# An MLP's layer norm moved behind its first matmul in a fused attention, MLP and FFN kernel

**Trace summary.** One profiled execution on the slowest core, in us unless ns is written; L12 is line 12 of the kernel. 1 busy time (PEld: TensorE's weight loads), 2 busy tenths in 40 slices (PEclk: granted clock), 3 DMA queues, 4 the chain that ended last, 5 costly groups with the idle time before them and its releaser, 6 DMA issues.

```text
span 96.2 us, 2559 instructions; the slowest of 8 cores (95.7 to 96.2 us)
## 1 busy us (share of the span) xinstructions
PE 88.9 (92%) x966; PEld 69.6 (72%) x966; DVE 70.3 (73%) x166; ACT 68.2 (71%) x126; POOL 57.5 (60%) x71
## 2 busy tenths in 40 slices
PE   3999898999999999999999999999989899999940
PEld 1345537777796897897897989899968247989930
DVE  2378598978768589789789889968773945749171
ACT  0447877999899779779787988799787506881600
POOL 6098699875949979969959999640040320800040
PEclk9999999999999999999999999999999999999999
DMA  0976618999799920000000000000000000000001
GB/s 12 251 189 76 253 26 273 263 307 258 260 412 424 395 100 0 7 0 0 3 7 0 7 0 0 0 7 0 7 0 0 0 0 0 3 0 10 0 7 55
DMA packets 3350, 8.69 MB, mean 90 GB/s; under 512 B 638, under 2 KB 1544, under 8 KB 3336
## 3 DMA queue, kind: packets, MB, share of 16 engines
q1 hardware_dynamic: 2736, 8.26, 27.0%
q10 hardware_dynamic: 600, 0.24, 1.0%
HBM read 5.74 MB, written 0.13 MB: 61 GB/s over the span
## 4 chain that ended last, share of the span: by engine, by line
PE 83%; DVE 6%; ACT 5%; issue 3%; DVEq 0%; ACTq 0%
PE ps L300 14%; PE ps L395 12%; PE ps L609 10%; PE ps L359 5%; PE ps L482 5%; PE ps L421 4%; PE ps L478 4%; PE ps L423 4%; PE ps L424 4%; PE ps L468 3%; PE ps L386 3%; ACT low_sink L728 2%; PE ps L400 2%; PE ps L451 2%; DVE negp L1028 2%
## 5 line engine op out<-in xcount | busy, mean ns | idle before, releaser
L923 POOL TENSOR_TENSOR plo<-p,phi 128x512 f16<-128x512 f32 x28 | 31.9, 1165 | 7.1 <-ACT phi L716 7.0
L1028 DVE TENSOR_REDUCE negp<-ps 128x2 f32<-128x1024 f32 x16 | 19.5, 1222 | 3.6 <-PE ps L364 3.4
L709 ACT ACTIVATE p<-ps 128x512 f32<-128x512 f32 x32 | 17.5, 595 | 6.1 <-PE ps L395 3.1
L395 PE MATMUL ps<-q,k 64*128 64x256 f32 x192 | 15.6, 285 | 0.0
L716 ACT ACTIVATE phi<-p 128x1024 f16<-128x1024 f32 x14 | 14.9, 1062 | 0.6
L395 PEld LDWEIGHTS ps<-q,k 64*128 64x128 f32 x192 | 13.8, 185 | 1.9 <-DVE val L1060 1.3
L421 PE MATMUL ps<-val,phi 128*128 128x65 f16 x112 | 11.7, 193 | 0.0
L423 PE MATMUL ps<-val,phi 128*128 128x64 f16 x112 | 11.7, 194 | 0.0
L424 PE MATMUL ps<-val,plo 128*128 128x65 f16 x112 | 11.6, 192 | 0.0
L421 PEld LDWEIGHTS ps<-val,phi 128*128 128x128 f16 x112 | 10.3, 96 | 0.8
L423 PEld LDWEIGHTS ps<-val,phi 128*128 128x128 f16 x112 | 10.3, 97 | 0.1
(11 more groups left out here) (194 smaller groups left out, 229.5 us busy)
## 6 DMA issues: line engine op xcount, KB each, us to landing
wf<-in_wf SPq DMA_DIRECT2D x2, 768.0 KB, 7.4
wfr<-wf SPq DMA_DIRECT2D x2, 768.0 KB, 12.4
wf<-in_wf SPq DMA_DIRECT2D x2, 512.0 KB, 11.3
wfr<-wf SPq DMA_DIRECT2D x2, 512.0 KB, 11.0
wqk<-in_wqk SPq DMA_DIRECT2D x2, 384.0 KB, 4.9
w<-in_w SPq DMA_DIRECT2D x2, 256.0 KB, 8.3
wv<-in_wv SPq DMA_DIRECT2D x1, 512.0 KB, 6.2
wo<-in_wo SPq DMA_DIRECT2D x1, 512.0 KB, 11.9
```

What stands on the lines that cost most here:

```text
L395: ins = pe.matmul(ps[:, bank, t * OWN_TOKENS:(t + 1) * OWN_TOKENS], w[HEAD[h], u, tile(kt)], m[HEAD[h], u, :], start=not once and n == 0, ...
L709: act.activation(p32[:, c, h, :], ps[:, st_bank("s", n), :], ACT.Exp, scale=1.0 / ROOT)\
L923: pool.tensor_tensor(plo[j % 2][:, c, h, :], p32[:, c, h, :], phi[j % 2][:, c, h, :], ALU.subtract)\
L1028: dve.tensor_reduce(negp[:].rearrange("p (h w) -> p h w", h=2)[:, :, t], ps[:, bank:bank + 2, :], AX, ALU.max, negate=True).then_inc(s["ma ...
```

**Old kernel.**

| what | value |
|---|---|
| time, median of 3 runs | 97.94 us (97.86 to 99.73) |
| profiled execution, its own time | 98.03 us |
| span in its profile, slowest core | 96.2 us (all cores 95.7 to 96.2) |
| busy: TensorE, VectorE, ScalarE, GpSimd | 88.9, 70.3, 68.2, 57.5 us |
| chain that ended last, by engine | PE 83%, DVE 6%, ACT 5%, issue 3% |
| TensorE idle, 17 to 62 us | 0.0 us |
| TensorE idle, 69.0 to 72.3 and 72.3 to 77.0 us | 0.4 and 0.5 us |

**Task.**

```python
# block 1, inside _L0_attn_ref, on _layernorm(x)
h = att @ Wo + bo + x
y = _ln(h, lnm_s, lnm_b)
m = jax.nn.gelu(y @ W1 + b1) @ W2 + b2
return m + h
...
x = x + _layernorm(_L0_attn_ref(_layernorm(x, axis=-1), ...), axis=-1)
x = x + _layernorm(_L0_ffn_ref(_layernorm(x, axis=-1), ...), axis=-1)
```

**Patch.** The first MLP layer takes the turned, unnormed sum h. Its product is copied to SBUF and multiplied by a diagonal matrix of the reciprocal deviations, which brings the norm's scale and turns the result at once. The mean is taken off by a 129th column of Wo (its negated row mean) and a bias bo whose mean is removed. The norm's bias goes through W1 into a new bias of the gelu. Five of the ten checks change place or engine: group 9 goes from ScalarE to VectorE, the ones of ScalarE stand ahead of the last pair, those of groups 4 and 9 behind the diagonals. Unread products: 8 for 10 at the start, 4 and 4 for 6 and 8 in the two norms, none in the MLP norm. `vec` is loaded on the SyncE queue ahead of w0, the later wqk waits for wv, and the copy to `fixed` goes from GpSimd to VectorE.

```diff
-START_PRODUCTS, START_COLUMNS, FIRST_PRODUCTS, TURN_PRODUCTS = 10, 256, 2, 2
-NORM_PRODUCTS, TWO_NORMS_PRODUCTS, SPLIT_PRODUCTS = 3, (6, 8), 2
+START_PRODUCTS, START_COLUMNS, FIRST_PRODUCTS, TURN_PRODUCTS = 8, 256, 2, 2
+NORM_PRODUCTS, TWO_NORMS_PRODUCTS, SPLIT_PRODUCTS = 3, (4, 4), 2
...
-LOW_BEHIND_STEPS = (3, 4)
-LOW_IN_DRAIN = 5
-LOW_BY_ACT = (6, 7, 8, 9)
+LOW_BEHIND_STEPS = (3,)
+LOW_IN_DRAIN = (4, 9, 5)
+LOW_BY_ACT = (6, 7, 8)
...
-YT_BANK = (TURNED, PV)
-M_BANK = ((0, 1), (KB, QB))
+HT_BANK = (TURNED, PV)
+G_BANK = (0, QB)
+M_BANK = ((1, KB), (TURNED, PV))
 A_BANK = (2, SC)
-LOW_BANK = TURNED
+LOW_BANK = QB
...
+                sp.dma_start(vec[:], a["vec"]).then_inc(s["vec_in"], 16)
                 sp.dma_start(w0[:], a["w0"]).then_inc(s["w0_in"], 16)
                 sp.dma_start(wv[:], a["wv"]).then_inc(s["wv_in"], 16)
-                sp.wait_ge(s["w0_in"], 16)
+                sp.wait_ge(s["wv_in"], 16)
...
-                sp.dma_start(wo[:], a["wo"]).then_inc(s["wo_in"], 16)
+                sp.dma_start(wo[:, :, 0:D], a["wo"]).then_inc(s["wo_in"], 16)
...
+                    if j in (0, PAIRS // 2):
+                        pe.wait_ge(s["wo_centred"], 1 + j // (PAIRS // 2))
                     if j == 0:
-                        pe.wait_ge(s["wo_in"], 16)
...
-                    ins = pe.matmul(ps[:, H_BANK[t], 0:D], attT[:, j, tile(t)], wo[:, j, :], start=j == 0, stop=j == LAST)
+                    ins = pe.matmul(ps[:, H_BANK[t], 0:D + 1], attT[:, j, tile(t)], wo[:, j, :], start=j == 0, stop=j == LAST)
...
                 for j in range(5, PAIRS):
                     project(j, 1)
-                pe.wait_ge(s["rows_in"], 16)
-                for t in range(QT):
+                def with_b2(t):
                     pe.matmul(ps[:, A_BANK[t], 0:D], ident[:], row("b2"), start=True, stop=False)
-                for t in range(QT):
-                    pe.wait_ge(s["h_made"], t + 1)
+
+                def with_h(t):
                     pe.matmul(ps[:, A_BANK[t], 0:D], ident[:], hid[:, t, :], start=False, stop=False)
-                keep_warm(NORM_PRODUCTS, FILL_BANK)
-                turn_tile(y, YT_BANK, s["y_made"], s["y_turned"], 0)
-                turn_tile(y, YT_BANK, s["y_made"], s["y_turned"], 1)
-                pe.wait_ge(s["mlp_in"], 32)
-
-                def mlp_in(t):
-                    pe.wait_ge(s[("yT_act", "yT_dve")[t]], 1)
+
+                def grow(t):
+                    pe.wait_ge(s["hT_made"], t + 1)
+                    pe.matmul(ps[:, G_BANK[t], 0:MLP], yT[:, tile(t)], w1m[:], start=True, stop=True).then_inc(s["grown_out"], 1)
+
+                def scale_by_norm(t):
+                    pe.wait_ge(s["grown_made"], t + 1)
+                    pe.wait_ge(s["diag_made"], t + 1)
                     for o in range(2):
-                        pe.matmul(ps[:, M_BANK[t][o], 0:P], w1m[:, tile(o)], yT[:, tile(t)], start=True, stop=True)\
+                        pe.matmul(ps[:, M_BANK[t][o], 0:P], grown[:, t, tile(o)], diag[:, t, :], start=True, stop=True)\
                             .then_inc(s["m1_out"], 1)
                 def mlp_out(t):
@@ -591,8 +597,22 @@
                         ins = pe.matmul(ps[:, A_BANK[t], 0:D], m1[:, k, tile(t)], w2m[:, k, :], start=False, stop=k == 1)
                     ins.then_inc(s["m2_out"], 1)
-                mlp_in(0)
-                mlp_in(1)
+                pe.wait_ge(s["rows_in"], 16)
+                pe.wait_ge(s["mlp_in"], 32)
+                for o in range(2):
+                    ins = pe.matmul(ps[:, G_BANK[0], o:o + 1], w1m[:, tile(o)], col("lnm_b"), start=True, stop=True)
+                ins.then_inc(s["b1_out"], 1)
+                turn_tile(hid, HT_BANK, s["h_made"], s["h_turned"], 0)
+                with_b2(0)
+                turn_tile(hid, HT_BANK, s["h_made"], s["h_turned"], 1)
+                pe.wait_ge(s["b1_all_made"], 2)
+                grow(0)
+                with_b2(1)
+                grow(1)
+                scale_by_norm(0)
+                with_h(0)
+                scale_by_norm(1)
+                with_h(1)
                 mlp_out(0)
                 mlp_out(1)
...
-                act.dma_start(vec[:], a["vec"]).then_inc(s["vec_in"], 16)
...
                     phi_part(i, 0)
                     if i == LAST - 1:
-                        low_bits_summed(LOW_BY_ACT[0])
+                        low_bits_summed(LOW_BY_ACT[1])
+                    if i == 2:
+                        act.wait_ge(s["rows_in"], 16)
+                        act.activation(low_sink[:, 0:D], row("bo"), ACT.Copy, scale=-1.0 / D, accum_out=mean_bo[:])\
+                           .then_inc(s["mean_bo_made"], 1)
                     if is_pair(i + 2):
                         keys_in(i + 2)
                     exp(i, 1, 0)
@@ -794,6 +817,9 @@
                     if i == 0:
                         values_hi(3)
                     phi_part(i, 1)
+                    if i == LAST - 2:
+                        low_bits_summed(LOW_BY_ACT[0])
+                low_bits_summed(LOW_BY_ACT[2])
...
-                for g in LOW_BY_ACT[1:]:
-                    low_bits_summed(g)
-                act.wait_ge(s["y_turned"], 1)
-                act.activation(yT[:, tile(0)], ps[:, YT_BANK[0], 0:P], ACT.Identity, bias=col("lnm_b"), scale=col("lnm_s"))\
-                   .then_inc(s["yT_act"], 1)
+                act.wait_ge(s["b1_out"], 1)
+                for o in range(2):
+                    act.activation(b1_all[:, o:o + 1], ps[:, G_BANK[0], o:o + 1], ACT.Identity, bias=col("b1", o))\
+                       .then_inc(s["b1_all_made"], 1)
+                for t in range(QT):
+                    act.wait_ge(s["h_turned"], t + 1)
+                    act.activation(yT[:, tile(t)], ps[:, HT_BANK[t], 0:P], ACT.Copy, scale=col("lnm_s")).then_inc(s["hT_made"], 1)
+                for t in range(QT):
+                    act.wait_ge(s["grown_out"], t + 1)
+                    act.activation(grown[:, t, :], ps[:, G_BANK[t], 0:MLP], ACT.Copy).then_inc(s["grown_made"], 1)
+                act.wait_ge(s["b1_all_made"], 2)
                 for t in range(QT):
                     for o in range(2):
                         act.wait_ge(s["m1_out"], 2 * t + o + 1)
-                        act.activation(m1[:, o, tile(t)], ps[:, M_BANK[t][o], 0:P], ACT.Gelu_apprx_tanh, bias=col("b1", o))\
+                        act.activation(m1[:, o, tile(t)], ps[:, M_BANK[t][o], 0:P], ACT.Gelu_apprx_tanh, bias=b1_all[:, o:o + 1])\
...
-                pool.wait_ge(s["fixed_in_s"], 32)
-                pool.tensor_copy(fixed[:], fixed_in[:]).then_inc(s["fixed_made"], 1)
...
                 def residual_bias():
                     shape = [P, QT, D]
-                    pool.tensor_tensor(xb[:], xb[:], row("bo").unsqueeze(1).to_broadcast(shape), ALU.add).then_inc(s["xb_made"], 1)
+                    pool.wait_ge(s["bo_made"], 1)
+                    pool.tensor_tensor(xb[:], xb[:], bo_centred[:].unsqueeze(1).to_broadcast(shape), ALU.add).then_inc(s["xb_made"], 1)
...
+                def centre_wo(part):
+                    pairs = slice(part * (PAIRS // 2), (part + 1) * (PAIRS // 2))
+                    if part == 0:
+                        dve.wait_ge(s["wo_in"], 16)
+                    done(dve.tensor_reduce(wo[:, pairs, D], wo[:, pairs, 0:D], AX, ALU.add))
+                    dve.tensor_scalar(wo[:, pairs, D], wo[:, pairs, D], -1.0 / D, None, ALU.mult).then_inc(s["wo_centred"], 1)
...
                 bound_parts()
+                dve.wait_ge(s["fixed_in_s"], 32)
+                dve.tensor_copy(fixed[:], fixed_in[:]).then_inc(s["fixed_made"], 1)
...
+                    if i == 2:
+                        centre_wo(0)
...
+                    if i == 3:
+                        dve.wait_ge(s["mean_bo_made"], 1)
+                        dve.tensor_scalar(bo_centred[:], row("bo"), mean_bo[:], None, ALU.add).then_inc(s["bo_made"], 1)
+                centre_wo(1)
@@ -1132,7 +1177,8 @@
-                low_bits_of(LOW_IN_DRAIN)
+                for g in LOW_IN_DRAIN[2:]:
+                    low_bits_of(g)
...
-                    dve.tensor_tensor(hid[:, t, :], ps[:, H_BANK[t], 0:D], xb[:, t, :], ALU.add).then_inc(s["h_made"], 1)
+                    dve.scalar_tensor_tensor(hid[:, t, :], ps[:, H_BANK[t], 0:D], ps[:, H_BANK[t], D:D + 1], xb[:, t, :],
+                                             ALU.add, ALU.add).then_inc(s["h_made"], 1)
                     dve.wait_ge(s["h_made"], t + 1)
                     statistics("h", t, hid[:, t, :])
                 dve.wait_ge(asked["h"], QT)
-                def normal(t):
+                for t in range(QT):
                     dve.wait_ge(rooted["h"], t + 1)
-                    dve.tensor_scalar(y[:, t, :], hid[:, t, :], tmv["h"][:, t, 0:1], tr["h"][:, t:t + 1], ALU.subtract, ALU.mult)\
-                       .then_inc(s["y_made"], 1)
-
-                normal(0)
```

(14 more changed lines are left out.)

**Forecast.** TensorE was taken as always busy from 17 to 62 us, so only start, drain and norms could move: 0.35 + 0.7 + 0.15 - 0.3 = 0.9 us saved, giving 97.0 us, range 96.0 to 98.3 us.

**After the run.** The kernel now needs 2.4% more time.

| | before | after |
|---|---|---|
| time, median | 98.07 us (97.86 to 99.73, 4 runs) | 100.32 us (100.15 to 100.78, 4 runs) |
| ratio | | 1.024, 95% interval 1.019 to 1.030 |
| spans of the eight cores | 95.7 to 96.2 us | 97.0 to 98.4 us |
| TensorE idle, 17 to 62 us, slowest core | 0.0 us | 0.9 us |

The change made the kernel slower by 2.4% (1.9 to 3.0%). Ratios here leave out executions in which one half of the chip ran slower or the time lay over 1.5% above the kernel's fastest, so a ratio need not be the quotient of two medians. The list of the cores has more in it than the slowest span: four cores end at 97.0 to 97.3 us and four at 98.0 to 98.4 us. Before, all eight lay within 0.5 us. So there are two things to find: what cost every core about 1.1 us, and what cost four cores another 1 us.

The account below looks back on a forecast made before the run.

Parts of the forecast that it names:

- Two fewer products save 0.15 us at the start: Start: eleven products fill TensorE until 6.17 us, past the first z; two fewer, each 0.43 us, save 0.15 us.
- the strongest way to a slower end: Start: fewer products keep TensorE at warm-up pace through first scores, some 2 us more, 99.0 us; slower by over 2%: 0.06.
- The centring of Wo should fit VectorE's slack: Centring of Wo on VectorE, about 0.9 us twice, should fit its slack, as checks of 0.63 us there did.
- TensorE, which was to stay busy from 17 to 62 us: From 17 to 62 us TensorE is always busy; the change adds nothing there beyond one column in 129.
- The MLP norm saves 0.35 us: MLP norm: raw sum turned and multiplied while the root is found; first gelu near 72.7 us, not 73.06; saves 0.35 us.
- The forecast's five terms: MLP norm: turn, copy, product, copy and diagonal product, 0.3 to 0.55 us each behind the first sum.
- Four unread products instead of eight save 0.7 us in the two norms: Two norms: eight unread products end at 79.06 us, z2 is ready from 78.05; with four, turns wait for z2, saving 0.7 us.
- Two more checks ahead of the last pair lose 0.3 us: Drain: two more checks overrun ScalarE's idle time; it is full to its last cast, which TensorE awaits; 0.3 us lost.

**Why the prediction was wrong.**

The forecast was 97.0 us, from 98, with a range of 96.0 to 98.3; the time was 100.32 us. The main cause is the start. With the ten unread products put back and the copy to `fixed` put back on GpSimd, and nothing else, the kernel took 98.53 us instead of 100.32. Two small VectorE instructions of the centring are the second cause: with these on ScalarE as well it took 97.54 us. Point by point:

- **"Two fewer products save 0.15 us at the start."** This is the step that failed most. It priced the products by the time they fill and not by what they do. In the kernel before with this edit alone, cores that kept the clock ended 0.2 to 0.4 us earlier, a little more than forecast, but of the other two one ran at 1.2 GHz until about 10.7 us and one fell back to it from 7.4 to 11 us; they ended at 97.3 and 97.4 us instead of 96. The products had kept TensorE busy until about the time the first z was there: eleven of them end at 6.17 us. Without two of them the core that fell back had stood still for 1.46 us ahead of its first transposition (6.27 us), though on other cores the clock was lost behind shorter waits too. The time is that of the slowest core, so what befalls a few cores befalls the kernel: in all four executions of the changed kernel the slowest core took 98.4 to 99.0 us and the fastest 96.6 to 97.0. The prediction named this as the strongest way to a slower end (some 2 us more, 99.0 us), but ended its range below it, at 98.3 us, and left 6% for slower by over 2%. Its size was not too small (the slow cores ended 0.9 us behind the others' median in the changed kernel and about 1.6 us in the kernel before with eight products), its chance was. The Trainium skill's page "TensorE: Matmul & The Clock Gate", section "What's actually happening", has it that "the default state is throttled, and activity releases the throttle"; these traces agree (0.43 us for 512 columns in the warm-up, 1.06 us instead of 0.59 us for a key product on the cores that stayed slow).
- **The copy to `fixed` was not in the sum at all.** It went from GpSimd, where it took 0.51 us early on, to VectorE behind a reduction that waits for wv. There it took 1.07 us, because GpSimd had an instruction under way, and TensorE waited for it on the cores that kept the clock. On the slowest core this turned a start that was 0.55 us ahead (first scores at 9.61 us against 10.16) into one that was 0.41 us behind (first maxima at 11.20 against 10.79). With the copy back on GpSimd alone, the cores that kept the clock ended about 0.8 us sooner. The wait also thinned TensorE's work (2.96 us busy of 4, 3.65 us before) and on some cores the clock fell right behind it, which cost the slowest one about 1.1 us more (98.4 us against 97.0 to 97.3 for the cores with the wait alone). With the ten products back but this wait in place, two cores still fell to 1.2 GHz at about 12 us and the kernel took 100.47 us, so the products alone were no cure.
- **"The centring of Wo should fit VectorE's slack."** It was compared with checks of 0.63 us that stood there without harm. The row sums are such a case and did no harm. The instruction behind them was not: scaling four elements took 0.51 us, and the centred bias, which the prediction did not mention, 1.01 us against 0.31 us for its like beside an idle GpSimd. Both ended with a GpSimd instruction under way, both delay the maxima, and every core loses 0.41 and 0.58 us. So TensorE, which was to stay busy from 17 to 62 us, stood idle for 0.6 to 1.0 us of it. Rewritten in another form on VectorE they took as long (1.08 us for the bias) and the kernel 100.66 us; on ScalarE the bias took 0.42 us, the steps were as short as before and TensorE was never idle in them.
- **"The MLP norm saves 0.35 us."** It saved nothing: 3.49 us from the first sum to the first gelu against 3.48. Turning, copying, multiplying, copying again and multiplying by the diagonal are as long in a row as the root, the norm and the turn they replace. The forecast's five terms ran from the first sum's end (69.87 us) to 72.7 us, 2.8 us; in the changed kernel it is 3.14 us (72.58 to 75.72). What the five leave out is what stands in front of them: the other tile's projections and four one-column products for the gelu's new bias, behind which the turn starts 0.41 us after the sum is ready, and 0.42 us on ScalarE to add that bias. This is read from the trace; no run moved them. The statistics behind the MLP even come 0.2 us later, with the residual's product ahead of the second layer in TensorE's order; that this order is the reason was not tested.
- **"Four unread products instead of eight save 0.7 us in the two norms."** This held. z2 is turned 0.58 us sooner behind the first sum although the MLP ends 0.21 us later, and z2 itself is ready as long behind the MLP as before, so the products gave 0.8 us. The whole tail gained 0.45 us.
- **"Two more checks ahead of the last pair lose 0.3 us."** They lost nothing: 5.73 us from the last step's shift to the last pair's low float16 parts, before and after. ScalarE's idle time took them up: it had stood idle for 0.60 us ahead of the last pair's first exponential, and there it no longer did.

So of the forecast gain of 0.9 us about 0.45 us was real, and 2.7 us of loss stood against it on the slowest core: 1.6 in the start, 1.1 in the steps.

**What to carry to other kernels.**

Unread products in front of the first real work are worth what they do for the clock on the unluckiest core, not the time they fill: look at every core's span before taking one out, and look at the start by its pace. Before giving VectorE even a tiny instruction with all its operands in SBUF, see what GpSimd does at that moment; a reduction, or the same work on ScalarE, did not wait here. And when two faults each spoil the slowest core, undoing them one at a time shows almost nothing (100.32 to 99.82 and to 100.47 us), while undoing both shows all (98.53 us).

**What the runs showed of the hardware.**

- Nine products in a row from 1.51 to 5.3 us did not bring all cores to the full clock by the time the real work began: on two of eight cores of the kernel before with eight full products the pace stayed at or fell back to 1.2 GHz before 11 us. With eleven products, to about 6.2 us, no core was slow between 8 and 11 us in any of the four profiled executions (32 cores); with nine it was 12 of 32. Over all executions of the kernel before with eleven, five of 32 still had a core that ended at 97.1 to 98.1 us; these were not traced.
- TensorE fell back to 1.2 GHz after short waits. In the changed kernel core 5's longest one between its first product and the fall was the 0.70 us for `fixed`, with 2.96 us busy between 8 and 12 us; core 1 fell at 7.6 us after one of 1.61 us. Core 3 waited 0.89 us for `fixed`, was busy for 2.77 us in the same stretch and kept its clock, so the same program gives both.
- A VectorE instruction held up by GpSimd shows no idle time in the profile. The wait is in its own duration: 0.51 us for four elements, 1.01 us where the same kind and size took 0.31 us, and for the copy to `fixed` 0.67, 0.82 or 1.07 us on three cores, each ending 0.22 us behind GpSimd's instruction.
